# Global attention: maxima over two heads at once, exps of one head in three banks, value products in one piece

### What is the reference?

```python
# L0 attention, x [2, 2048, 128] here, H = 16 heads, HD = 8
qkv = jnp.einsum('bnc,cd->bnd', x, w_qkv)          # x is normalised first (pre-norm)
qkv = qkv.reshape(b, n, 3, H, HD).transpose(2, 0, 3, 1, 4)
q, k, v = (qkv[0], qkv[1], qkv[2])
q = q * scale
attn = jnp.einsum('bhnd,bhmd->bhnm', q, k)
attn = jax.nn.softmax(attn, axis=-1)
out = jnp.einsum('bhnm,bhmd->bhnd', attn, v)
out = out.transpose(0, 2, 1, 3).reshape(b, n, c)
return jnp.einsum('bnc,cd->bnd', out, w_proj) + b_proj
...
# then an FFN with weights rounded to FP4, a windowed attention layer pair
# with ReLU FFNs, and six layers of local rotary attention (window 32)
```

### Which lines change?

pM becomes two double banks and pS three single ones. The two heads of a pair are computed by two matmuls into one double bank and reduced by one instruction of 128x1024. An exp covers one head. The rows of maxima go through a bank of pS. The value products of a key tile are issued in one piece after its four exps, behind the four scores of the next key tile. The fp4, window and rotary stages are untouched.

```diff
-    NU = HPG * NQT * NKB
+    NU = HPG // 2 * NQT * NKB
...
-        pM = k.ps("pM", [P, 3, 512])
-        pS = k.ps("pS", [P, 4, 512])
+        pM = k.ps("pM", [P, 2, 2, 512])
+        pS = k.ps("pS", [P, 3, 512])
...
-        units = [(n, qt, 2 * jj + r, kb) for n in range(STEPS) for qt in range(NQT) for jj in range(HPG // 2)
-                 for kb in range(NKB) for r in range(2)]
-        LEAD, ROW_LAG, OUT_KT = 12, 2, 3
+        units = [(n, qt, jj, kb) for n in range(STEPS) for qt in range(NQT) for jj in range(HPG // 2) for kb in range(NKB)]
+        LEAD, ROW_LAG, OUT_KT = 6, 2, 3
...
+        pairs, score_uses = [], []
+        mid, tail = {}, {}
+        def put_pair(slot, use):
+            slot.append(("pair", len(pairs)))
+            pairs.append(use)
+        def put_row(slot, n, qt):
+            slot.append(("row", len(score_uses)))
+            score_uses.append(("row", n, qt))
 
         first, rows_due = [], {}
         for u in units[0:NU]:
-            put(first, ("unit",) + u)
-            if u[2:] == (HPG - 1, NKB - 1) and u[1]:
-                put(first, ("row", 0, u[1] - 1))
-        put(first, ("row", 0, NQT - 1))
+            put_pair(first, ("unit",) + u)
+            if u[2:] == (HPG // 2 - 1, NKB - 1) and u[1]:
+                put_row(first, 0, u[1] - 1)
+        put_row(first, 0, NQT - 1)
         done = NU
         for n in range(STEPS):
             for kt in range(KT):
                 now = units[done:share(n, kt)]
                 done += len(now)
-                scored, valued = before.setdefault((n, kt), []), after.setdefault((n, kt), [])
+                two, three = mid.setdefault((n, kt), []), tail.setdefault((n, kt), [])
+                for j in range(HPG):
+                    score_uses.append(("scores", n, kt, j))
                 for u in now[0:2]:
-                    put(scored, ("unit",) + u)
-                for use in rows_due.pop((n, kt), []):
-                    put(scored, use)
+                    put_pair(two, ("unit",) + u)
+                for qt in rows_due.pop((n, kt), []):
+                    put_row(three, n + 1, qt)
                 for u in now[2:]:
-                    put(valued, ("unit",) + u)
+                    put_pair(three, ("unit",) + u)
                 if kt == OUT_KT and n:
-                    put(valued, ("output", n - 1))
-                for m, qt, j, kb in now:
-                    if (j, kb) == (HPG - 1, NKB - 1):
-                        rows_due.setdefault((n, kt + ROW_LAG), []).append(("row", m, qt))
+                    put_pair(three, ("output", n - 1))
+                for m, qt, jj, kb in now:
+                    if (jj, kb) == (HPG // 2 - 1, NKB - 1):
+                        rows_due.setdefault((n + (kt + ROW_LAG) // KT, (kt + ROW_LAG) % KT), []).append(qt)
+                        assert m == n + 1 and kt + ROW_LAG < KT
         last = []
-        put(last, ("output", STEPS - 1))
+        put_pair(last, ("output", STEPS - 1))
         assert not rows_due
-        index = {use: i for i, use in enumerate(stream)}
         ordinal = {u: i for i, u in enumerate(units)}
-        def bank(use):
-            return pM[:, index[use] % 3, :]
+        place = {use: i for i, use in enumerate(score_uses)}
+        def pair_bank(i):
+            return pM[:, i % 2, :, :]
+        def score_bank(i):
+            return pS[:, i % 3, :]
...
-            def bank_free(use):
-                if index[use] < 3:
+            def pair_free(i):
+                if i < 2:
                     return
-                what, *of = stream[index[use] - 3]
+                what, *of = pairs[i - 2]
                 if what == "unit":
                     pe.wait_ge(max_sb, ordinal[tuple(of)] + 1)
-                elif what == "row":
+                else:
+                    pe.wait_ge(o_out, of[0] + 1)
+            def score_free(i):
+                if i < 3:
+                    return
+                what, *of = score_uses[i - 3]
+                if what == "row":
                     pe.wait_ge(m_row, of[0] * NQT + of[1] + 1)
                 else:
-                    pe.wait_ge(o_out, of[0] + 1)
-            def max_unit(use):
-                _, n, qt, j, kb = use
+                    n, kt, j = of
+                    pe.wait_ge(e_sb, (n * KT + kt) * HPG + j + 1)
+            def max_pair(i):
+                _, n, qt, jj, kb = pairs[i]
                 gi, q0 = n // NQ, n % NQ * QC + qt * P
                 if (n % NQ, qt, kb) == (0, 0, 0):
-                    pe.wait_ge(stacked[gi % 2][j], loaded(gi))
-                bank_free(use)
-                rows = stack(j)
-                nc.tensor.matmul(bank(use), qst[rows, gi % 2, j // 2, q0:q0 + P],
-                                 kst[rows, gi % 2, j // 2, kb * 512:(kb + 1) * 512], start=True, stop=True).then_inc(max_ps, 1)
-            def max_row(use):
-                _, n, qt = use
+                    for r in range(2):
+                        pe.wait_ge(stacked[gi % 2][2 * jj + r], loaded(gi))
+                pair_free(i)
+                for r in range(2):
+                    rows = stack(r)
+                    last = nc.tensor.matmul(pair_bank(i)[:, r, :], qst[rows, gi % 2, jj, q0:q0 + P],
+                                            kst[rows, gi % 2, jj, kb * 512:(kb + 1) * 512], start=True, stop=True)
+                last.then_inc(max_ps, 1)
+            def max_row(i):
+                _, n, qt = score_uses[i]
                 pe.wait_ge(m_split, n * NQT + qt + 1)
-                bank_free(use)
+                score_free(i)
                 for j in range(HPG):
-                    last = nc.tensor.matmul(bank(use)[max_rows(j), j // 2 * P:(j // 2 + 1) * P], mpart[:, qt, j, :],
+                    last = nc.tensor.matmul(score_bank(i)[max_rows(j), j // 2 * P:(j // 2 + 1) * P], mpart[:, qt, j, :],
                                             const["identb"][:, :], start=True, stop=True)
                 last.then_inc(m_ps, 1)
 
-            def turn_output(use):
-                n = use[1]
+            def turn_output(i):
+                n = pairs[i][1]
                 pe.wait_ge(o_sb, n + 1)
-                bank_free(use)
+                pair_free(i)
                 for qt in range(NQT):
-                    last = nc.tensor.transpose(bank(use)[:, qt * P:(qt + 1) * P], oS[:, qt * P:(qt + 1) * P],
+                    last = nc.tensor.transpose(pair_bank(i)[:, 0, qt * P:(qt + 1) * P], oS[:, qt * P:(qt + 1) * P],
                                                const["ident"][:, :])
                 last.then_inc(o_tp, 1)
 
-            def through_bank(i):
-                {"unit": max_unit, "row": max_row, "output": turn_output}[stream[i][0]](stream[i])
-            def scores(n, kt, hp):
+            def between(slot):
+                for kind, i in slot:
+                    if kind == "row":
+                        max_row(i)
+                    elif pairs[i][0] == "unit":
+                        max_pair(i)
+                    else:
+                        turn_output(i)
+            def scores(n, kt, j):
                 par, q0 = n // NQ % 2, n % NQ * QC
-                if kt == 0 and hp == 0:
+                if kt == 0 and j == 0:
                     pe.wait_ge(m_row, (n + 1) * NQT)
-                pe.wait_ge(e_sb, max((n * KT + kt) * 2 + (hp - 1), 0))
-                for j in (2 * hp, 2 * hp + 1):
-                    rows = stack(j)
-                    last = nc.tensor.matmul(pS[:, j, :], kst[rows, par, j // 2, kt * P:(kt + 1) * P],
-                                            qst[rows, par, j // 2, q0:q0 + QC], start=True, stop=True)
-                last.then_inc(s_ps, 1)
-            def times_v(n, kt, hp):
-                if kt == 0 and hp == 0:
+                i = place["scores", n, kt, j]
+                score_free(i)
+                rows = stack(j)
+                nc.tensor.matmul(score_bank(i), kst[rows, par, j // 2, kt * P:(kt + 1) * P],
+                                 qst[rows, par, j // 2, q0:q0 + QC], start=True, stop=True).then_inc(s_ps, 1)
+            def times_v(n, kt):
+                if kt == 0:
                     pe.wait_ge(v_in, n // NQ + 1)
                     pe.wait_ge(o_sb, n)
-                pe.wait_ge(e_sb, (n * KT + kt) * 2 + (hp + 1))
-                for j in (2 * hp, 2 * hp + 1):
+                pe.wait_ge(e_sb, (n * KT + kt + 1) * HPG)
+                for j in range(HPG):
                     last = nc.tensor.matmul(pO[32 * j:32 * j + 32, :], vst[:, n // NQ % 2, kt, j, :], pe_[:, kt % 2, j, :],
                                             start=(kt == 0), stop=(kt == KT - 1))
-                if hp == 1:
-                    last.then_inc(pv_done, 1)
-            for i in first:
-                through_bank(i)
+                last.then_inc(pv_done, 1)
+            def values_before(n, kt):
+                if kt:
+                    times_v(n, kt - 1)
+                elif n:
```

(73 more changed lines are left out.)

### What does the profiler show before the change?

How to read it: one execution, slowest core, us unless ns; L and a number is a source line. 1 busy time by engine, 2 the same in 40 slices (tenths; PEclk the granted TensorE clock), 3 DMA queues, 4 the chain that set the end, 5 groups by cost and what they waited for, 6 DMA issues and landing times. The chain is left out here.

```text
span 2175.6 us, 48400 instructions; the slowest of 8 cores (2129.1 to 2175.6 us)
## 1 busy us (share of the span) xinstructions
PE 1785.2 (82%) x19037; PEld 1008.0 (46%) x19037; DVE 1621.4 (75%) x2955; ACT 1433.5 (66%) x2128; POOL 541.0 (25%) x873
## 2 busy tenths in 40 slices
PE   3688888889888885444999769747999999999996
PEld 2111111111111112233888557634777777777776
DVE  5689999999999966985444534447898888888882
ACT  2067888888888885323666447625887788878775
POOL 3000001000000000110000300026666556555650
PEclk8589999999999997667999989978998889878886
DMA  3100000000000001002000220010101010100000
GB/s 96 58 1 1 1 9 23 1 1 31 1 1 1 1 1 41 0 0 68 22 3 3 58 48 2 2 48 22 34 12 31 15 47 17 42 12 12 2 2 7
DMA packets 57825, 42.23 MB, mean 19 GB/s; under 512 B 26276, under 2 KB 53352, under 8 KB 56832
## 3 DMA queue, kind: packets, MB, share of 16 engines
q1 hardware_dynamic: 57332, 38.35, 6.4%
q10 hardware_dynamic: 268, 0.79, 0.1%
HBM read 33.98 MB, written 5.05 MB: 18 GB/s over the span
## 5 line engine op out<-in xcount | busy, mean ns | idle before, releaser
L1021 DVE TENSOR_REDUCE fa_mxb<-fa_pM 128x1 f32<-128x512 f32 x1024 | 638.3, 683 | 85.9 <-PE fa_pM L912 84.4
L1009 ACT ACTIVATE fa_pexp<-fa_pS 128x1024 f32<-128x1024 f32 x512 | 520.7, 1024 | 136.4 <-PE fa_pS L943 108.4
L912 PE MATMUL fa_pM<-A_kst,A_qst 51*128 51x512 bf16 x1024 | 318.4, 402 | 99.1 <-DVE fa_mxb L1021 57.9
L912 PEld LDWEIGHTS fa_pM<-A_kst,A_qst 51*128 51x128 bf16 x1024 | 76.1, 93 | 490.3 <-DVE fa_mxb L1021 392.1
L953 PE MATMUL fa_pO<-fa_pexp,A_vst 128*32 128x512 f32 x2048 | 278.2, 606 | 0.1
L943 PE MATMUL fa_pS<-A_qst,A_kst 51*128 51x512 bf16 x1024 | 253.2, 383 | 4.9 <-ACT fa_pexp L1009 2.8
L2270 POOL TENSOR_TENSOR D_qc<-D_qc,D_qs 128x256 f32<-128x256 f32 x256 | 180.6, 728 | 126.9 <-DVE D_ss L2181 126.7
L2304 POOL TENSOR_TENSOR D_qn<-D_qc,D_rn 128x512 f32<-128x512 f32 x128 | 158.1, 1266 | 122.8 <-issue 122.8
L869 POOL CAST fa_mpart<-fa_mx 128x4 bf16<-128x4 f32 x64 | 12.4, 193 | 640.5 <-DVE fa_mx L1025 640.5
L1913 PE MATMUL D_pj<-D_wqk,D_xs 128*128 128x512 f32 x256 | 144.8, 693 | 14.3 <-DVEq L2166 12.7
L2178 DVE TENSOR_TENSOR D_qc<-D_pj,D_rot_q 128x512 f32<-128x512 f32 x128 | 87.4, 683 | 49.1 <-PE D_pj L1913 39.7
(11 more groups left out here) (296 smaller groups left out, 3455.3 us busy)
## 6 DMA issues: line engine op xcount, KB each, us to landing
D_wqk<-L_ffn_Wqkv SPq DMA_DIRECT2D x6, 1024.0 KB, 5.4
D_wv<-L_ffn_Wqkv SPq DMA_DIRECT2D x6, 512.0 KB, 5.7
D_wo<-L_ffn_Wo SPq DMA_DIRECT2D x6, 512.0 KB, 4.1
D_w<-L_ffn_W SPq DMA_DIRECT2D x6, 341.0 KB
A_qst<-q_parts SPq DMA_DIRECT2D x28, 64.0 KB
A_kst<-k_parts SPq DMA_DIRECT2D x14, 128.0 KB
q_parts<-sp_parts SPq DMA_DIRECT2D x4, 384.0 KB, 2.8
k_parts<-sp_parts SPq DMA_DIRECT2D x12, 128.0 KB, 2.7
```

Source lines behind the costliest of these rows:

```text
L912: nc.tensor.matmul(bank(use), qst[rows, gi % 2, j // 2, q0:q0 + P], kst[rows, gi % 2, j // 2, kb * 512:(kb + 1) * 512], start=True, stop=T ...
L1009: nc.scalar.activation(pe_[:, kt % 2, 2 * hp:2 * hp + 2, :], pS[:, 2 * hp:2 * hp + 2, :], ACT.Exp, scale=float(HD0) ** -0.5).then_inc(e_sb, 1)
L1021: nc.vector.tensor_reduce(mxb[:, qt, j, kb:kb + 1], bank(use), AX.X, ALU.max).then_inc(max_sb, 1)
```

### How fast was the old version?

| | |
|---|---|
| median of 3 runs | 2149.83 us (2149.61 to 2153.28) |
| span of the profiled execution, slowest core | 2175.6 us |
| spans of the eight cores | 2129.1 to 2175.6 us |
| granted clock of TensorE, die 0 and die 1 | 0.908 and 0.892 |
| TensorE busy | 1785.2 us (82%) |
| VectorE busy | 1621.4 us (75%) |
| ScalarE busy | 1433.5 us (66%) |
| GpSimd busy | 541.0 us (25%) |

### Did it help?

Faster: a run takes 1.7% less time than it did.

The changed kernel took 2114.05 us (median of 4 runs, 2110.53 to 2139.43), against 2150.92 us for the kernel before on the same chip (4 runs, 2149.61 to 2153.28): 37 us less, a ratio of 0.9825 with a 95% interval of 0.9809 to 0.9841. In some executions of every kernel the cores of one die show a lower granted clock and take longer: ratios, and the medians under Experiments, leave these out (here the run of 2139.43 us), and spans of single cores are compared where the granted clock was 0.905 to 0.913.

What follows compares the result with a forecast made beforehand. The prediction took VectorE to bound global attention, with ScalarE and the score chain close behind. A step was to fall from 44.8 to about 42.5 us; 16 x 2.3 is 37 us less, giving 2113 us, range 2075 to 2172.

Steps and rivals of the forecast that it cites:

- VectorE sets the pace: In global attention, VectorE was taken as the bound: maxima keep it busy 268.1 of 300 us, 44.8 us a step.
- A wide maximum saves 59 us, all of it on the engine that bounds the stage: Maxima in global attention: one 128x1024 reduction takes about 1135 ns for 1250, 59 us over 512 pairs, all on VectorE.
- The two matmuls of a pair overlap, so TensorE gets lighter: Maxima's matmuls in global attention: a pair's two sit in different row halves and overlap, lightening TensorE; no size given.
- The value products between two scores, with three score banks, come close to the new bound: TensorE's chain in global attention: value products, 1.06 us, stand between last score and next, close to the new bound.
- The forecast of 42.5 us a step: Expected step length in global attention after the change, from 44.8 us before.
- ScalarE needs 38 to 42 us of a step: ScalarE in global attention: four single exps cost 2.15 to 2.40 us; with row and output copies 38 to 42 us.
- the slower outcome: Global attention: exps don't overlap, ScalarE needs 42 us and waits 5 us, 47 us a step, about 2185 us; slower 0.24.
- 2.3 us off each of 16 steps: Global attention's steps: each of 16 was to lose 2.3 us, 37 us less in all.

### Why the time came out right and the reasons did not

**The main cause.** In both kernels the pace of a plain key tile (one of the 16 blocks of 128 keys in a step, without the rows of maxima) is set by a loop through TensorE's program order, and the change shortened it by 0.25 us, from 2.70 to 2.45 us. Before, the fourth unit of maxima (128 queries by 512 keys) waited until the first one's bank was reduced, 1.18 us after the first was issued; behind it stood the scores of two heads and then the value products, 0.53 us after the wait; these took another 1.0 us. Now the wait is that of the fourth score for the exp of the first, 1.13 us, and only that score stands between the wait and the value products: 0.32 us. So 0.21 of the 0.25 us come from what is queued between the last wait and the value products. Two runs show it. With one unit moved behind the scores, in the kernel before and nothing else changed, the key tile fell to 2.49 us, the step from 44.8 to 42.9 us and the lowest time from 2148.9 to 2120.0 us. With one pair of maxima moved behind the fourth score, in the changed kernel, the key tile rose to 2.66 us and the step from 41.6 to 44.2 us; its cores at a granted clock of 0.907 to 0.913 took 2129 to 2138 us, where those of the changed kernel took 2088 to 2104. The order alone gave 1.9 of the 3.2 us that a step lost. The new banks and the shorter exps changed the wait itself only from 1.18 to 1.13 us; they were not tested one by one, and neither was the cost of the key tiles that carry or follow a row, which lost 0.15 to 0.18 us each.

**VectorE sets the pace.** This was the step of the prediction that failed. It was read from VectorE's busy time on the maxima, 268.1 of 300 us. With its maxima cut by 38 ns each in the kernel before, which is 2.4 us a step, only 0.8 us of a step went. In the changed kernel 74 ns less per wide maximum changed nothing: 41.59 us a step both times. And in the last step of the changed kernel, which has no maxima beside it, a key tile took 2.45 us all the same. Only at the start, where the 64 maxima of the first step run alone, did VectorE set the pace: there 74 ns less for each of 32 wide maxima, 2.4 us in all, took 2.3 us off (from 47.3 to 45.0). The Trainium skill, Perfetto Trace Analysis, Identifying the Most-Contended Engine, says to take the engine of highest occupancy for the bottleneck and optimize it first. This case's traces do not bear that out for VectorE at 89 to 91%. The Trainium skill, Perfetto Trace Analysis, Optimization Strategy, says to look at the gaps of that engine and at what blocks it, and that one gap repeating can mean too few buffers. The first part agrees: a gap of 0.22 us before the maxima of a plain key tile was there in the trace before, and it led to TensorE's order. The buffers were not what it took: with the same three banks and one unit moved, VectorE's idle time before its maxima fell from 23.0 to 12.7 us in 300 us.

**A wide maximum saves 59 us, all of it on the engine that bounds the stage.** The place was wrong, and the size too large. A pair cost 1176 ns net (271.6 us for 231) against the 1135 forecast and 1250 for two: over 512 pairs 38 us of VectorE's time in place of 59. But with each pair reduced by two narrow instructions the kernel took 2108.5 us and 41.6 us a step. What the width bought in the steps is nothing, and 1.7 us at the start; at 0.61 us apiece four narrow ones take 2.44 us and still fit the 2.45 us of the loop. It would begin to count if the loop got shorter.

**The two matmuls of a pair overlap, so TensorE gets lighter.** They do overlap: 0.38 us for two in different rows, and 0.59 us when both lie in the same rows. The Trainium skill, TensorE: Matmul & The Clock Gate, Part 3, says that matmuls in different row groups run at the same time, and the trace agrees. But with pairs made of one head, whose matmuls share rows, the step took 41.9 us in place of 41.6: the pairs stand where TensorE would wait for an exp anyway.

**The value products between two scores, with three score banks, come close to the new bound.** This chain is the new bound. It was in the prediction, as the runner-up; it should have been added up. Its terms were in the profile before: two scores of 0.38 us, an activation of 512 elements 0.60 us, value products 1.06 us, together 2.42 us as an estimate, and 2.45 us was measured. The forecast of 42.5 us a step was 0.9 us too long, and it stood without a sum: 16 such key tiles are 39.2 us, and the rows of maxima and the output bring the step to 41.6.

**ScalarE needs 38 to 42 us of a step.** The exps overlap: four of 603 ns take 2.06 us, so they come every 0.49 us and the step's exps need about 33 us (239.1 us for 463), 36.5 with the row and output copies of 3.5 us. Splitting the exps cost ScalarE next to nothing (220.0 us for 215 double ones is 32.7 us a step), and the slower outcome that rested on it did not come.

**Why 2113 us was nearly the 2114 us measured.** That was luck: two errors cancelled. The forecast took 2.3 us off each of 16 steps. The 13 steps in the middle gave 3.2 us each, 41.7 us in all where 30 were forecast. The start and the first step gave 8.6 us, and the last two took 8.0 back. The last step was forgotten: it has no maxima, and before the change it ran at ScalarE's pace, with exps of two heads back to back, 24 of them in 22.49 us or 1.87 us a key tile:

```profile
805.90 22.49 ACT L1009 ACTIVATE fa_pexp<-fa_pS 128x1024 f32<-128x1024 f32 x24 [0.48 <-PE fa_pS L943]
```

Now the new loop holds it at 2.45 us too, and it takes 32.1 us in place of 25.5. In the end the stage was 42 us shorter on core 4, 5 us more than forecast. Cores at a granted clock of 0.905 to 0.911 gained about as much, from 2129.1 to 2146.9 us down to 2088.0 to 2103.6; the slowest core gained only 37 us, and where it lost the other 5 was not traced.

### What carries over to other kernels?

When an in-order engine waits once in each round and has a long block behind that wait, add up the round trip: wait, what is queued between the wait and the block, the block. If the sum is the period, then only its terms count, and an instruction moved out of the place between wait and block is worth the time by which it kept the block back (0.21 us here, both ways); an engine at 90% beside it may be worth nothing. Look also at the stretch where the bounding work is absent (here the last step), since a new loop holds there too and can cost what the old one did not.

### What was not expected of the hardware?

In the last step TensorE's clock fell on some cores of the changed kernel. Stretches of core 0: busy time of each engine, then the granted clock, the DMA share and GB/s.

```profile
700.00:720.00 20.00, 18.83 (x133) 4.61 (x133) 18.24 (x19) 17.68 (x37) 1.78 (x10) 1.00 0.01 1
720.00:740.00 20.00, 19.14 (x136) 4.47 (x136) 18.62 (x19) 17.56 (x36) 1.95 (x10) 1.00 0.00 1
740.00:750.00 10.00, 7.78 (x56) 1.85 (x52) 1.34 (x3) 8.78 (x19) 0.98 (x5) 1.00 0.01 2
750.00:760.00 10.00, 8.47 (x44) 1.35 (x36) 0.00 (x0) 7.59 (x15) 0.00 (x0) 0.73 0.00 0
760.00:780.00 20.00, 18.39 (x68) 2.85 (x64) 16.13 (x16) 10.33 (x20) 2.10 (x1) 0.50 0.00 1
```

While the maxima ran, TensorE was busy 19 of 20 us. When they ended at about 740 us it was busy 7.8 of 10 us, and then the granted clock went from 1.00 to 0.50, which is 2.4 to 1.2 GHz. From there a key tile took 3.75 us in place of 2.45: the exps' timeline on this core shows them wait 1.69 us each time.

```profile
781.20 2.06 ACT L1034 ACTIVATE fa_pexp<-fa_pS 128x512 f32<-128x512 f32 x4 [1.69 <-PE fa_pS L969]
784.95 2.06 ACT L1034 ACTIVATE fa_pexp<-fa_pS 128x512 f32<-128x512 f32 x4 [1.69 <-PE fa_pS L969]
```

Cores 0 and 7 ended the stage at 821.5 us, core 4, at the full clock with the same program and 15.6 of 20 us busy from 760 to 780 us, at 801.3 us. From 740 to 750 us core 4 had been busy 7.6 us, hardly less than core 0, so why two cores fell and six did not is open. In their profiled runs the changed kernel with maxima over 476 keys had two such cores and the one with pairs of one head had one; the one with two narrow reductions had none, and neither had the one with the second pair moved behind the fourth score. Whether the 2108.5 us of the narrow reductions against 2114.05 us comes from that is left open, since the two were not measured side by side. The kernel before kept the full clock up to 820 us on every core. The slowest core of the changed kernel was one whose clock had not fallen there: the stages behind take 1310 us on core 4 (2111.6 less 801.3) and 1289 us on core 0 (2110.1 less 821.5), which hid this cost in the time of the slowest core.
